# The tables of ranks' positions and ranks' factors in f32 beside bf16 one-hots, in a vision tower with a product-key memory

**Profile.** The page is one execution under the profiler, slowest core; times in us unless marked ns, Lnnn a source line. Parts: engine busy times, 40 slices in busy tenths (PEclk is TensorE's granted clock), DMA queues, the critical chain, the costliest instruction groups (busy, mean ns, idle before and its releaser), DMA issues. The chain is left out here.

```text
span 14564.4 us, 253002 instructions
## 1 busy us (share of the span) xinstructions
PE 10272.3 (71%) x64936; PEld 8925.7 (61%) x64936; DVE 9263.1 (64%) x47509; ACT 8222.4 (56%) x25382; POOL 10680.0 (73%) x11093
## 2 busy tenths in 40 slices
PE   5666777777777777777777777777777777777544
PEld 4556666666666666666666666666666666666433
DVE  4666666666666666666666666666666666666551
ACT  3555565565556556555655555655656565565432
POOL 1777777777777777777777777777777777777774
PEclk7767667666667667776766767766777666676655
DMA  1222322222222322232222222222222222222221
GB/s 42 77 74 79 81 76 81 81 75 81 80 77 79 81 81 76 81 82 75 81 81 77 79 79 82 76 80 80 75 81 81 79 78 81 79 78 80 78 77 44
DMA packets 599492, 1123.01 MB, mean 77 GB/s; under 512 B 279153, under 2 KB 284739, under 8 KB 597734
## 3 DMA queue, kind: packets, MB, share of 16 engines
q0 software_dynamic: 354816, 727.37, 19.6%
q1 hardware_dynamic: 243046, 377.42, 8.3%
HBM read 1042.37 MB, written 63.72 MB: 76 GB/s over the span
## 5 line engine op out<-in xcount | busy, mean ns | idle before, releaser
L1115 POOL DMA_INDIRECT G<-in_table,rows_at x11088 | 10679.7, 963 | 3715.2 <-issue 3355.3
L1035 ACT ACTIVATE GW<-G,weight 128x128 f32<-128x128 f32 x11088 | 3651.2, 491 | 560.4 <-DMA G<-in_table,rows_at 414.4
L1496 DVE SCALAR_TENSOR_TENSOR E<-ps_d,E 128x256 f32<-128x256 f32 x1584 | 667.4, 421 | 2328.3 <-ACT E L1015 2319.2
L1513 DVE TENSOR_REDUCE kv_sum<-GW 128x128 f32<-128x2048 f32 x693 | 1576.6, 2275 | 350.0 <-ACT GW L1035 349.0
L762 PE MATMUL ps_a<-T,E 128*128 128x128 f32 x6336 | 1576.1, 393 | 234.8 <-DVE E L1496 230.8
L762 PEld LDWEIGHTS ps_a<-T,E 128*128 128x128 f32 x6336 | 1287.7, 282 | 456.9 <-issue 444.5
L926 ACT ACTIVATE P_hid<-ps,nb,rq 99x99 f32<-99x99 f32 (+1 forms) x2048 | 948.4, 476 | 687.0 <-DVE nb L1241 678.5
L775 PE MATMUL ps_d<-sr,c_pick 128*128 128x128 bf16 x9504 | 1234.4, 273 | 15.1 <-ACT sims L999 15.1
L1456 DVE SCALAR_TENSOR_TENSOR sims<-cell_no,placef,pair_rows 128x50 f32<-128x50 f32 x5544 | 1123.4, 266 | 6.4 <-issue 4.7
L775 PEld LDWEIGHTS ps_d<-sr,c_pick 128*128 128x128 bf16 x9504 | 1009.8, 129 | 96.0 <-issue 30.6
L610 PE MATMUL ps<-v,PT 99*99 99x64 f32 x6144 | 869.7, 301 | 202.2 <-DVE O L1250 201.3
(11 more groups left out here) (233 smaller groups left out, 22971.0 us busy)
## 6 DMA issues: line engine op xcount, KB each, us to landing
T<-dense_rows SPq DMA_DIRECT2D x792, 256.0 KB
G<-in_table,rows_at POOLq DMA_INDIRECT x11088
kv_rows<-kv_sum SPq DMA_DIRECT2D x99, 512.0 KB
r_kv<-kv_rows SPq DMA_DIRECT2D x64, 792.0 KB
pix<-in_pixT SPq DMA_DIRECT2D x66, 594.0 KB
xb<-xn_rows SPq DMA_DIRECT2D x99, 32.0 KB
r_h<-h_rows SPq DMA_DIRECT2D x64, 49.5 KB
r_x<-xn_rows SPq DMA_DIRECT2D x64, 49.5 KB
```

The lines of the kernel that those rows point to most:

```text
L1035: ins = nc.scalar.activation(scaled_rows[:, :, j], rows[:, j * 2 * D:(j + 1) * 2 * D], ACT.Copy, scale=weight[b][:, g, j:j + 1])
L1115: pool.indirect_dma_start(G[SLOT[b * NG + g]][:, j * 128:(j + 1) * 128], None, c["table"], bass.IndirectOffsetOnAxis(ap=rows_at[b][:, g * ...
L1496: nc.vector.scalar_tensor_tensor(out=E[(n - 1) % 3][:], in0=ps_d[(n - 1) % 2][:, 2 * TILE:4 * TILE], scalar=float(TOPK), in1=E[(n - 1) % 3 ...
L1513: added = nc.vector.tensor_reduce(kv_sum[:, :, hh, :], scaled_rows.rearrange("p (a d) k -> p a d k", a=2), AX.X, ALU.add)
```

**Starting point.**

| what | value |
|---|---|
| time, median of 3 runs | 14557.17 us (14543.77 to 14557.4) |
| the profiled execution | 14566.19 us, span 14564.4 us |
| GpSimd busy | 10680.0 us (73%) in 11093 instructions |
| TensorE busy | 10272.3 us (71%) |
| VectorE busy | 9263.1 us (64%) in 47509 instructions |
| ScalarE busy | 8222.4 us (56%) |
| mean granted TensorE clock | 0.686 of full speed |

**Reference program.**

```python
q = (x @ Wq_pk).reshape(b, n, P, HEADS, DIM_KEY).transpose(2, 0, 1, 3, 4)
sim = jnp.einsum('pbnhd,pkhd->pbnhk', q, pk_keys)
scores, idx = jax.lax.top_k(sim, PK_TOPK)                       # 16 of 64, two halves
score = (scores[0][..., :, None] + scores[1][..., None, :]).reshape(b, n, HEADS, 256)
final_scores, pk_idx = jax.lax.top_k(score, FINAL_TOPK)         # 16 pairs
final_indices = jnp.take_along_axis(index, pk_idx, axis=-1)
final_scores = jax.nn.softmax(final_scores, axis=-1)
...
k = jnp.einsum('bnhk,bnhkd->bnhd', kv_scores, keys_table[ind])
v = jnp.einsum('bnhk,bnhkd->bnhd', kv_scores, values_table[ind])
```

**Modification.** Two small tables of a tile become f32 instead of bf16: the positions of the 16 best keys of each half, and the factors of the 16 ranks. The grid of key numbers `keys_k` and the array `rank_of` stay bf16. The comparison then has one bf16 and one f32 operand and writes bf16, and so has the multiplication. The values themselves are small whole numbers and the same in either type.

```diff
         keys_k = sb("keys_k", [TILE, NK, TOPK], BF16)
-        idx_at = sb("idx_at", [TILE, ND, 2, TOPK], BF16)
+        idx_at = sb("idx_at", [TILE, ND, 2, TOPK])
         cuts = sb("cuts", [TILE, ND, TOPK])
-        cut_at = sb("cut_at", [TILE, ND, 2, TOPK], BF16)
+        cut_at = sb("cut_at", [TILE, ND, 2, TOPK])
```

**Outcome.** Run time went up by 1.1%.

The changed kernel takes 14710.92 us (median of 5 runs, 14699.01 to 14715.96), the kernel before 14554.65 us beside it (5 runs): a ratio of 1.0108, 95% interval 1.0097 to 1.012. It is slower by about 156 us, and the profiled spans differ by 14709.0 - 14564.4 = 144.6 us. The profiled execution of the kernel before took 14566.19 us, a little above its median, so the two differences need not agree to 10 us.

The account below looks back on a forecast made before the run. The prediction took GpSimd's chain of 11088 gathers to bound the kernel. Two longer holds a tile in 99 tiles, 198 x 1.04 = 206 us, less a little absorbed by waits for ScalarE, gave 14755 us, between 14685 and 14790.

Parts of the forecast that it names:

- The loss of the fast form: The two wide VectorE instructions: f32 tables lose the fast bf16 form, about 2.25 us each for 2048 elements against some 1.21.
- The size of the holds: GpSimd gathers beside the wide VectorE instructions: each held for the whole extra 1.04 us, 198 x 1.04 = 206 us.
- The mis-sized term: GpSimd's waits for ScalarE: may absorb a little of the 206 us of longer gathers, 8 us by the reflection's count.
- The way to the other side: Mixed wide instructions do not hold up GpSimd: 0.5 us each given back, 99 us, about 14458 us; chance of faster 0.10.
- the prediction's opening step: GpSimd bounds the kernel: 11088 gathers run one behind the other, so whatever lengthens a gather goes into the end time.

**Why the prediction was right, and where a term was mis-sized.**

The forecast was 14755 us, slower, between 14685 and 14790; the kernel took 14710.92.

**The main cause.** GpSimd issues 11088 gathers one behind the other, and a gather that meets one of the two wide VectorE instructions, with two operands from SBUF, is held until about the end of that instruction. With f32 tables the two wide instructions of each tile run 2.28 us instead of 1.21. The gathers beside them were held for 305 us in all instead of 78, all gathers together became 207.0 us longer (10679.7 to 10886.7), and the kernel 156 us. That the operands and not VectorE's time did this was shown directly: with copies of 2267 to 2274 ns from one operand in place of both, and so with about as much VectorE work, GpSimd's busy time fell to 10571.3 us and the kernel was 0.13% slower than before; with the bf16 instructions kept and 2.15 us a tile of one-operand work added, it was also 0.13% slower, against 1.08% for the change.

The Trainium skill has this as a rule: "SBUF — State Buffer", section "Who interferes with whom", says that a VectorE instruction with two SBUF inputs contends with a GpSimd instruction that reads SBUF, as its second input comes through the shared read interface. The traces agree, with a gather of 2.65 us beside the two-operand comparison and of 0.94 us beside the one-operand copy; that it is the read interface no run here shows.

**The loss of the fast form.** The prediction put the mixed instruction at 2.25 us, on a line through two shorter f32 and mixed instructions; it took 2.28. In "VectorE: DVE Perf Modes", section "What auto-detection actually checks", the Trainium skill asks that every tensor be 16-bit for the mode that it calls 2×_1P. The times agree with that: one small f32 operand, broadcast over 64 keys, took the instruction from 1214 ns to 2280.

**The size of the holds, right in part by luck.** The prediction held that nearly every wide instruction already meets a gather, so that only the extra length of 1.04 us counts: 198 x 1.04 = 206 us. The 207.0 us measured for all gathers look like a hit, but two differences cancel in them. Before the change only 152 of the 198 instructions held a gather; after it all 198 did, so that the holds grew by 227 us, 1.15 each. And the other gathers were together 20 us shorter in the trace after, which no step of the prediction foresaw and the change does not explain.

**The mis-sized term: what was absorbed.** The prediction let the waits of GpSimd for ScalarE take "a little", 8 us of 206. This is the main reason why the time came out below the forecast. Between the traces these waits fell from 158.0 us in 89 places to 75.4 in 2, or by 82.6; 23.0 of this came back as ordinary issue gaps, so that about 60 us of the longer gathers were paid out of waiting time. The run with one f32 table shows it again: 111.9 us of longer gathers, but only 48 to 60 us of time. The row of GpSimd's waits could have given this beforehand: 158.0 us less the one wait of 74.8 at the start leaves 83 us in 88 places, and with an issue gap of 0.30 us that stays at each, some 57 us that longer gathers could eat.

**The way to the other side.** The prediction priced the case without holds at 0.5 us an instruction given back, 99 us, and so at 14458 us. With one-operand instructions of the same length the holds did go, 78 us or 0.39 an instruction, and with the shorter other gathers GpSimd was busy for 108.7 us less. But the time did not follow: the waits for ScalarE rose from 158.0 to 259.0 us, and the kernel took 0.13% more than before. The kernel with the bf16 instructions and added one-operand work, which keeps 88 us of holds at nearly the same VectorE work, took 14572.32 us against 14569.98 without them. So this case would not have ended at 14458 us, and the prediction's opening step, that GpSimd bounds the kernel, holds in one direction only. The kernel before stands where two paces meet: gathers that get longer cost time after the first 60 us or so, and gathers that got shorter gained nothing. What sets the second pace, ScalarE's own work or what it waits for, was not taken apart, and a run without holds and with short VectorE work was not made.

**What to carry to other kernels.**

An engine that is busy for 73% of the span can set its length, if most of the rest is its own issue gap: look at the list of its waits before its share. Where GpSimd issues gathers without a pause, the length of a VectorE instruction with two SBUF operands can become GpSimd time, and here the type of one small operand doubled that length; the one-operand reductions of the same length that were tried held no gather. And before a lengthening of the pacing engine is added up, take off the waits that this engine still has: here about 60 of 207 us went there, and taking 88 us of holds away bought nothing. A total that agrees with a forecast can still be made of parts that do not, so count the parts.

**What the runs showed that was not expected.**

- The pace behind the gathers lies close: with 108.7 us of GpSimd time taken away, the waits for ScalarE grew by 101.0 us (158.0 to 259.0).
- A held gather ends 0.82 us after the wide instruction, at 1.21 us of length and at 2.28 us alike. At 1.21 us, just under the 1.25 us from one gather to the next, 46 of 198 instructions held no gather; at 2.28 us every one held one.
- 2.15 us a tile of one-operand VectorE work, 212.7 us in all, cost 0.13% (about 19 us) on a VectorE that is busy for 65% of the span; the waits of GpSimd for ScalarE were 179.7 us (115 of them) there, against 158.0 us (89) before.
- A reduction over an axis of one element copied 2048 bf16 elements in 2267 to 2274 ns and held no gather beside it (0.3 us over 198 of them): here a way to copy that left GpSimd alone, at 1.1 ns an element.
